# Last block of a gated feed-forward layer: quarters of 256 columns in a program of its own, and one store a block

## The edit

Block 7's feed-forward gets instructions of its own on PE, ACT, DVE and POOL, and the result of every block is stored with one transfer.

- `res` of block 6 is formed after DVE has written `hblk` of block 7, and no longer before it.
- The hidden row's scaling and rounding `ha` moves from ACT to DVE. The transposes of the residual (`x1k`) come before those of `hq` on PE.
- Gate and up are four quarters of 256 columns, with a PSUM bank for each product but two that share one in turn. ACT's sigmoids and squares and POOL's products with `lnw` work on quarters; the last quarter's product with `lnw` is on DVE.
- The sum of squares is one reduction of four columns on DVE. `c_avg` is formed ahead as `c_gu2 * c_mean` on POOL, and `c_var` is one operation on DVE. Only the power -0.5 stays on POOL; `c_norm`, `c_va`, `c_vinv`, `c_vs`, `c_vrnd` are all on DVE.
- Of the rounding, quarters 0 and 1 are on DVE and 2 and 3 on ACT. Transposes, copies and down products go by quarters.

```diff
--- before.py
+++ after.py
@@ -177,6 +177,7 @@
         sq = sb("sq", [P, 512], BF16)
         ssq = sb("ssq", [P, 2], F32)
         vmax = sb("vmax", [P, 4], F32)
+        ssq4 = sb("ssq4", [P, 4], F32)
         vt = w0[2][:, I:2 * I]
         vq = sb("vq", [P, I], BF16)
         vqT = sb("vqT", [P, IC, P], BF16)
@@ -233,6 +234,7 @@
         out_ok, hneg_ok, hist_ok = sem("out_ok"), sem("hneg_ok"), sem("hist_ok")
         kl_ok, va_ok, cout_ok, cm_ok, hblk_ok, mrs_ok, ms16_ok = (
             sem(n) for n in ("kl_ok", "va_ok", "cout_ok", "cm_ok", "hblk_ok", "mrs_ok", "ms16_ok"))
+        hv3_ok, vt_ok = sem("hv3_ok"), sem("vt_ok")
         grow_ok, zpad_ok, ncopy_ok = sem("grow_ok"), sem("zpad_ok"), sem("ncopy_ok")
         wnd_ok, wnu_ok = sem("wnd_ok"), sem("wnu_ok")
 
@@ -286,6 +288,14 @@
         def gate_cols(par, u):
             at = (par * STEPS + u) * GC
             return slice(at, at + GC)
+
+        LAST = NBLK - 1
+        TG_BANK = [psA_bank[0], pk[0], pk[2], psB_bank[0]]
+        TU_BANK = [psA_bank[1], pk[1], pk[3], psA_bank[0]]
+        tsig = [sig[:, 0:256], sig[:, 256:512], sig0[:, 0:256], sig0[:, 256:512]]
+
+        def quarter(t, q):
+            return t[:, 256 * q:256 * q + 256]
 
         W1_STEP = [9, 10, 11, 12, 13, 16, 17, 18, 19, 20, 22, 24]
         w1_bank = [(psA_bank if c < 5 else psB_bank)[c % 2] for c in range(12)]
@@ -335,15 +345,14 @@
             def store(blk, at):
 
                 sp.wait_ge(res_ok, blk + 1)
-                for b in range(B):
-                    sp.dma_start(out[b, bass.ds(at, STEPS), :], res[b * STEPS:(b + 1) * STEPS, :]).then_inc(out_ok, 16)
+                sp.dma_start(out[:, at:at + STEPS, :], res[:, :]).then_inc(out_ok, 16)
 
             store(0, 0)
             for i in range(NBLK // 2 - 1):
                 store(i * 2 + 1, i * (2 * STEPS) + STEPS)
                 store(i * 2 + 2, i * (2 * STEPS) + 2 * STEPS)
             store(NBLK - 1, (NBLK - 1) * STEPS)
-            sp.wait_ge(out_ok, 16 * B * NBLK)
+            sp.wait_ge(out_ok, 16 * NBLK)
 
 
         @block.gpsimd
@@ -465,7 +474,20 @@
                 pool_block(i * 2 + 1, True, True)
                 pool_block(i * 2 + 2, True, True)
             pool_block(NBLK - 1, False, True)
-            pool_block(NBLK, False, True)
+            pool.wait_ge(hdiv_ok, NBLK)
+            nc.gpsimd.tensor_tensor(c_g[:, :], c_inv[:, :], wmean[:, 0:1], ALU.mult).then_inc(fcoef_ok, 1)
+            nc.gpsimd.tensor_tensor(c_u[:, :], c_inv[:, :], wmean[:, 1:2], ALU.mult).then_inc(fcoef_ok, 1)
+            pool.wait_ge(fcoef_ok, LAST * 8 + 2)
+            nc.gpsimd.tensor_tensor(c_gu[:, :], c_g[:, :], c_u[:, :], ALU.mult).then_inc(fcoef_ok, 1)
+            pool.wait_ge(fcoef_ok, LAST * 8 + 3)
+            nc.gpsimd.tensor_tensor(c_gu2[:, :], c_gu[:, :], c_gu[:, :], ALU.mult).then_inc(fcoef_ok, 1)
+            pool.wait_ge(fcoef_ok, LAST * 8 + 4)
+            nc.gpsimd.tensor_tensor(c_avg[:, :], c_gu2[:, :], c_mean[:, :], ALU.mult).then_inc(cm_ok, 1)
+            for q in range(3):
+                pool.wait_ge(hu_ok, LAST * 4 + q + 1)
+                nc.gpsimd.tensor_tensor(quarter(hv, q), quarter(hg, q), quarter(lnw, q), ALU.mult).then_inc(hv_ok, 1)
+            pool.wait_ge(fcoef_ok, LAST * 8 + 6)
+            nc.gpsimd.tensor_tensor(c_rstd[:, :], c_var[:, :], negh[:, :], ALU.pow).then_inc(fcoef_ok, 1)
 
 
         @block.scalar
@@ -677,8 +699,31 @@
                 act_block(i * 2 + 1, 1, True, True)
                 act_block(i * 2 + 2, 0, True, True)
             act_block(NBLK - 1, 1, False, True)
-            for u in range(STEPS):
-                act_ffn(u, NBLK - 1)
+            act_ffn(11, LAST)
+            act_ffn(6, LAST)
+
+            def tail_sigmoid(q):
+                act.wait_ge(g1_ps, LAST * 2 + q + 1)
+                act.wait_ge(fcoef_ok, LAST * 8 + 1)
+                nc.scalar.activation(tsig[q], quarter(TG_BANK[q], 0), ACT.Sigmoid, scale=c_g[:, :]).then_inc(sig_ok, 1)
+
+            def tail_square(q):
+                act.wait_ge(hu_ok, LAST * 4 + q + 1)
+                nc.scalar.activation(quarter(yc, q), quarter(hg, q), ACT.Square, accum_out=ssq4[:, q:q + 1]).then_inc(ssq_ok, 1)
+
+            tail_sigmoid(0)
+            tail_sigmoid(1)
+            tail_sigmoid(2)
+            tail_square(0)
+            tail_sigmoid(3)
+            for q in range(1, 4):
+                tail_square(q)
+            act.wait_ge(vscale_ok, NBLK)
+            for q in range(2, 4):
+                nc.scalar.activation(quarter(vt, q), quarter(hv, q), ACT.Identity, bias=magic[:, :], scale=c_vrnd[:, :]).then_inc(vrnd_ok, 1)
+            for q in range(4):
+                act.wait_ge(vqT_ps, LAST * 2 + q + 1)
+                nc.scalar.copy(flat(vqT[:, 2 * q:2 * q + 2, :]), pk[q][:, 0:P].bitcast(BF16)).then_inc(vqT_ok, 1)
 
 
         @block.tensor
@@ -1000,8 +1045,40 @@
                 pe_block(i * 2 + 1, 1, True, True)
                 pe_block(i * 2 + 2, 0, True, True)
             pe_block(NBLK - 1, 1, False, True)
-            for u in range(STEPS):
-                pe_ffn(u, NBLK - 1, 1, False)
+            pe_ffn(1, LAST, 1, False)
+            pe_ffn(10, LAST, 1, False)
+            pe_ffn(5, LAST, 1, False)
+            pe.wait_ge(hqT_ok, NBLK)
+            for q in range(4):
+                for bank, w, done in ((TG_BANK[q], w1gT, g1_ps), (TU_BANK[q], w1uT, u1_ps)):
+                    if q == 3 and done is u1_ps:
+                        pe.wait_ge(hg_ok, LAST * 4 + 1)
+                    for c in range(KC):
+                        mm = nc.tensor.matmul(quarter(bank, 0), hqT[:, c, :], quarter(w[:, c], q), start=(c == 0), stop=(c == KC - 1))
+                    mm.then_inc(done, 1)
+
+            def tail_transpose(q):
+                pe.wait_ge(vq_ok, LAST * 2 + q + 1)
+                for i in range(2):
+                    c = 2 * q + i
+                    mm = nc.tensor.transpose(pk[q][:, 64 * i:64 * i + 64].bitcast(BF16), vq[:, c * P:(c + 1) * P], identb[:, :])
+                mm.then_inc(vqT_ps, 1)
+
+            def tail_down(q):
+                pe.wait_ge(vqT_ok, LAST * 2 + q + 1)
+                for c in range(2 * q, 2 * q + 2):
+                    mm = nc.tensor.matmul(psB_bank[1][:, H:2 * H], vqT[:, c, :], w1dT[:, c, :], start=(c == 0), stop=(c == IC - 1))
+                if q == 3:
+                    mm.then_inc(y_ps, 1)
+
+            tail_transpose(0)
+            tail_transpose(1)
+            tail_transpose(2)
+            pe.wait_ge(x1k_ok, NBLK)
+            tail_down(0)
+            tail_transpose(3)
+            for q in range(1, 4):
+                tail_down(q)
 
 
         @block.vector
@@ -1336,7 +1413,7 @@
                 if at == 63:
                     dve.wait_ge(y_ps, blk + 1)
                     dve.wait_ge(cout_ok, blk + 1)
-                    wait(dve, out_ok, blk * (16 * B))
+                    wait(dve, out_ok, blk * 16)
                     dve.wait_ge(x1k_ok, blk + 1)
                     v.scalar_tensor_tensor(res[:, :], psB_bank[1][:, H:2 * H], c_out[:, :], x1k[:, :], ALU.mult, ALU.add).then_inc(res_ok, 1)
 
@@ -1351,6 +1428,8 @@
                         select(1, b)
 
             def dve_slot(u, mid, blk, par, ffn0, ffn1):
+                if blk == LAST and u == STEPS - 1 and not mid:
+                    return
                 first = ffn1 and u == 2
                 if first:
                     dve_ffn(u, mid, blk - 1, 1 - par)
@@ -1432,9 +1511,69 @@
                 dve_block(i * 2 + 1, 1, True, True)
                 dve_block(i * 2 + 2, 0, True, True)
             dve_block(NBLK - 1, 1, False, True)
-            for u in range(STEPS):
-                for mid in (True, False):
-                    dve_ffn(u, mid, NBLK - 1, 1)
+            dve_ffn(0, True, LAST, 1)
+            dve_ffn(31, False, LAST - 1, 0)
+            dve_ffn(1, False, LAST, 1)
+            dve_ffn(2, True, LAST, 1)
+            dve_ffn(2, False, LAST, 1)
+            dve.wait_ge(hrec_ok, NBLK)
+            v.tensor_scalar(ha[:, :], psB_bank[0][:, 0:H], c_s[:, :], MAGIC, ALU.mult, ALU.add).then_inc(hrnd_ok, 1)
+            dve_ffn(4, True, LAST, 1)
+
+            def tail_gate(q):
+                dve.wait_ge(sig_ok, LAST * 2 + q + 1)
+                v.tensor_tensor(quarter(hg, q), tsig[q], quarter(TG_BANK[q], 0), ALU.mult).then_inc(hg_ok, 1)
+                dve.wait_ge(hg_ok, LAST * 4 + q + 1)
+                dve.wait_ge(u1_ps, LAST * 2 + q + 1)
+                v.tensor_tensor(quarter(hg, q), quarter(hg, q), quarter(TU_BANK[q], 0), ALU.mult).then_inc(hu_ok, 1)
+
+            def tail_max(q):
+                if q < 3:
+                    dve.wait_ge(hv_ok, LAST * 2 + q + 1)
+                else:
+                    dve.wait_ge(hv3_ok, 1)
+                v.tensor_reduce(vmax[:, q:q + 1], quarter(hv, q), AX.X, ALU.max, apply_absolute_value=True).then_inc(vmax_ok, 1)
+
+            tail_gate(0)
+            tail_gate(1)
+            tail_max(0)
```

(37 more changed lines are left out.)

## What the kernel has to compute

```python
# x: (4, 256, 256)
x = x + mx_ffn(topk_mask(fside, cond, x))          # layer 0: block-scaled gated FFN on a 0/1 mask
hs = gru_scan(cond, x)                             # layer 1: GRU over 256 time steps, strictly in order
def bit_linear(x, w):                              # 8-bit rows times ternary weights
    return einsum('bsh,oh->bso', act_quant(x), weight_quant(w))
h = silu(bit_linear(hs, w_gate)) * bit_linear(hs, w_up)     # 1024 wide
h = ln_weight * h * rsqrt(mean(h * h, -1) + 1e-6)
x = x + bit_linear(h, w_down)
# act_quant: s = 127 / max(max|row|, 1e-5); clip(round(x * s), -128, 127) / s
```

## The kernel as it stood

| | us |
|---|---|
| time, median of 3 runs (lowest to highest) | 584.49 (582.68 to 585.27) |
| the profiled execution's own time | 585.28 |
| its span in the profile | 583.6 |
| PE busy | 459.2 (79%) |
| DVE busy | 439.4 (75%) |
| ACT busy | 307.4 (53%) |
| POOL busy | 88.0 (15%) |

### Its profile

How to read it: one execution, slowest core, us unless ns; L and a number is a source line. 1 busy time by engine, 2 the same in 40 slices (tenths; PEclk the granted TensorE clock), 3 DMA queues, 4 the chain that set the end, 5 groups by cost and what they waited for, 6 DMA issues and landing times.

```text
span 583.6 us, 24261 instructions
## 1 busy us (share of the span) xinstructions
PE 459.2 (79%) x9741; PEld 369.0 (63%) x9741; DVE 439.4 (75%) x2309; ACT 307.4 (53%) x1572; POOL 88.0 (15%) x194
## 2 busy tenths in 40 slices
PE   2000775755879999999999999999999999977762
PEld 2000564544669878867876887788678778866541
DVE  4999989998887688668758866875886687557543
ACT  4269886663456355545644554564455456444423
POOL 2040000010030006003200500320050032002002
PEclk9555556555655555555555555555555555555557
DMA  8404100000000000000000000000000000000000
GB/s 301 168 1 146 71 2 1 3 1 1 3 3 3 3 3 4 3 13 3 4 3 12 4 3 11 4 3 3 12 3 4 12 4 3 4 12 3 4 11 9
DMA packets 8329, 12.58 MB, mean 22 GB/s; under 512 B 764, under 2 KB 6936, under 8 KB 8216
## 3 DMA queue, kind: packets, MB, share of 16 engines
q1 hardware_dynamic: 8072, 10.50, 5.3%
q10 hardware_dynamic: 144, 0.52, 0.2%
HBM read 9.98 MB, written 1.05 MB: 19 GB/s over the span
## 4 chain that ended last, share of the span: by engine, by line
PE 67%; DVE 18%; ACT 8%; issue 4%; DMA 1%; POOL 1%; SPq 0%; POOLq 0%; DVEq 0%; ACTq 0%
PE pk L924 38%; PE psA L827 8%; PE psA L766 7%; PE psA L695 4%; DVE hpart L1380 3%; PE psB L801 2%; PE psB L699 2%; ACT cnt_sb L507 2%; PE psB L884 1%; ACT rrow L627 1%; DVE pk L1375 1%; ACT wq L498 1%; PE psB L792 1%; ACT zrow L629 1%; DVE mxa L1050 1%
## 5 line engine op out<-in xcount | busy, mean ns | idle before, releaser
L924 PE MATMUL pk<-hpart,whi 128*128 128x4 f16 (+1 forms) x5120 | 226.9, 167 | 0.0
L924 PE MATMUL pk<-hpart,wlo 128*128 128x4 f16 x3072 | 186.9, 168 | 24.3 <-DVE hpart L1380 19.2
L924 PEld LDWEIGHTS pk<-hpart,wlo 128*128 128x128 f16 x3072 | 142.6, 105 | 92.1 <-DVE hpart L1380 89.5
L924 PEld LDWEIGHTS pk<-hpart,whi 128*128 128x128 f16 x5120 | 195.7, 103 | 0.0
L627 ACT ACTIVATE rrow<-pk 128x8 f32<-128x8 f32 x256 | 46.3, 181 | 138.0 <-PE pk L924 136.2
L1375 DVE TENSOR_TENSOR_SCAN pk<-rrow,pk 128x24 f32<-128x24 f32 x256 | 54.2, 212 | 70.2 <-ACT rrow L627 58.6
L629 ACT ACTIVATE zrow<-pk 128x8 f32<-128x8 f32 x256 | 46.1, 180 | 63.0 <-PE pk L924 63.0
L1380 DVE TENSOR_TENSOR_SCAN hpart<-zrow,pk 128x24 f16<-128x24 f32 x256 | 52.1, 203 | 30.3 <-ACT pk L631 29.6
L695 PE MATMUL psA<-onesb,hit 128*128 128x1 bf16 x512 | 30.1, 169 | 45.9 <-DVE hit L1096 45.8
L827 PE MATMUL psA<-x1buf,wih 128*128 128x128 f32 x184 | 64.2, 459 | 0.5 <-DVE x1buf L1415 0.5
L695 PEld LDWEIGHTS psA<-onesb,hit 128*128 128x128 bf16 x512 | 23.5, 107 | 51.0 <-issue 43.5
(11 more groups left out here) (244 smaller groups left out, 751.5 us busy)
## 6 DMA issues: line engine op xcount, KB each, us to landing
w_g<-in_L_ffn_w_gate_dram SPq DMA_DIRECT2D x2, 1024.0 KB, 6.2
w_u<-in_L_ffn_w_up_dram SPq DMA_DIRECT2D x2, 1024.0 KB, 7.4
w_d<-in_L_ffn_w_down_dram SPq DMA_DIRECT2D x2, 1024.0 KB, 8.0
xs<-in_x_dram SPq DMA_DIRECT2D x4, 256.0 KB, 6.1
out_dram<-res SPq DMA_DIRECT2D x32, 32.0 KB, 1.6
whh<-in_L_cond_W_hh_dram SPq DMA_DIRECT2D x1, 768.0 KB, 9.7
wih<-in_L_cond_W_ih_dram SPq DMA_DIRECT2D x1, 768.0 KB, 10.9
cond_bc<-in_cond_dram ACTq DMA_DIRECT2D x1, 512.0 KB, 4.8
```

The source lines that it names most:

```text
L924: mm = nc.tensor.matmul(o, lhsT, rhs, start=False, stop=(last is not None and k == KC - 1), skip_group_check=True)
```

## Forecast, written ahead of the run

The GRU's steps bound the kernel until about 561 us; the change acts on the 22.5 us chain behind them. Terms 0.4 + 0.15 + 0.3 + 1.3 + 0.3 + 1.1 = 3.55 us saved give 580.9 us, range 579.0 to 582.8.

## Measured

The kernel needs nearly the same time, 0.44% less.

The new kernel takes 582.07 us (median of 5 runs, 580.58 to 582.5), the old one 584.49 us beside it (median of 5, 582.68 to 585.27). The ratio is 0.9956, with a 95% interval of 0.9936 to 0.9975. That is 2.42 us less by the medians and about 2.6 us less by the ratio. The new time lies in the predicted range (579.0 to 582.8), 1.2 us above the predicted 580.9, and the change of 0.44% falls into the class "within 0.5%", to which the prediction gave 0.31; it gave 0.66 to "faster by over 0.5%".

The account below looks back on a forecast made before the run.

Parts of the forecast that it names:

- the sixth, the store: End of the last block: one store issued at 580.3 us replaces four issued 0.42 us apart; 1.1 us saved.
- a shorter way from the gated values to the row's factor: Last up product to end of `c_vrnd`: 4.0 us becomes about 2.7 us; 1.3 us saved, the largest term.
- the last product's quarter on VectorE: Within the row factor's stretch: a quarter on DVE takes 0.3 to 0.4 us, against POOL's 1.27 us over 512 columns.
- Head, from the copy of the last state to the first gate product: Start of block 7's feed-forward: `res` of block 6 moved behind `hblk` saves 0.4 us, `ha` on DVE 0.15 us.
- The rounding of the hidden row on VectorE: At the head, `ha` moves from ACT, 0.57 us, to DVE, estimated 0.42 us; 0.15 us saved.
- Gating: Gate and up: first sigmoid after two products instead of four, still paced by sixteen products and DVE's eight operations; 0.3 us saved.
- Rounding to the last result: From `c_vrnd` to the down products: quarters on two engines start 0.6 us sooner, last transposes take 0.3 us; 0.3 us net.
- The other side, about 585.5 us: Last block: DVE becomes the tail's bottleneck, small quarters cost nearly what halves did, single store lands late; no separate chance given.

## Review

### Why the prediction was right in its direction and range, and too high in its gain

The kernel got 2.42 us faster by its medians (584.49 to 582.07 us; ratio 0.9956, interval 0.9936 to 0.9975), and the stretch behind the last GRU step 2.49 us shorter (22.63 to 20.14 us). The forecast was 3.55 us less, added up from six terms. Five of them gave 2.93 us together where 2.45 us were forecast, and the sixth, the store, cost 0.44 us where it was to save 1.1 us. The store's error alone would have put the time at about 582.5 us; what the other five gave beyond their forecast hid a part of it, and that part is luck.

**Main cause of the gain: a shorter way from the gated values to the row's factor.** This stage, from the start of the last square to the start of the rounding, fell from 4.12 to 2.75 us, 1.37 us, against 1.3 us forecast. With the small factors alone put back on GpSimd the stage took 3.49 us, so 0.74 us are their move to VectorE with two operations fewer: 0.57 us between the sum of squares and the power of -0.5, where the two operations went, and only 0.17 us behind the power. The rest can be read from the two traces: from the start of the last square to the start of the sum `c_ss` it took 1.27 us before and 0.67 after. Squaring a quarter instead of a half gives 0.22 of these 0.60 us. The other 0.38 are a queue: before, the squares were read out at 571.87 us, but `c_ss` on GpSimd stood behind the 1.27 us product with the norm's weight and started 0.54 us later; now it is VectorE's and starts 0.16 us after the read-out. The forecast had the size right and one of its reasons wrong: it counted the last product's quarter on VectorE as part of the gain. With that product back on GpSimd the stage took 2.63 us, 0.12 us less than with it on VectorE, because on GpSimd it runs beside the power's inputs and isn't what the power waits for.

**The step that failed: one store was to save 1.1 us and costs 0.44 us.** The forecast took the single store to start where the first of four had started and to land in nearly the time of one of them, 1.8 us after its issue began, because only the issues (0.42 us apart) seemed to set the end. It landed about 3.3 us after: its issue took 0.54 us and SyncE then waited 2.8 us for it. From the start of the last `res` to the end of the span it is 3.80 us with four stores and 4.24 us with one. With four stores put back into the new kernel it was 3.74 us, and with one store put into the old kernel 4.24 us, and the old kernel's time rose by 0.13% (ratio 1.0013, interval 1.0003 to 1.0023). The reason is the destination's shape. Its outer size is 4 (the batch), and 128 packets of 1 KB took 1.8 us, at 95 GB/s for most of the second half, with 4 closing packets (those under 512 B); written to 128 rows in a line, the same bytes took 0.5 us at up to 378 GB/s, with 16 closing packets, and the stretch 2.60 us. The four old stores had 16 closing packets each. Taking one closing packet for each DMA engine used, the transfer went through four engines instead of sixteen; the mean busy share of the sixteen engines fits that, 0.23 and 0.26 in the two parts of the slow transfer and 0.74 in the fast one. The Trainium skill, page "DMA: Bandwidth & Descriptors", section "Why a DMA increments its semaphore by 16 and not by 1", says that the number of engines is the largest up to 16 that divides the outer sizes of both sides: for 4 rows of batch against 128 partitions that is 4, for the old 32 against 32 it is 16. The counts of closing packets (4, 16 a store, and 16) agree.

**Head, from the copy of the last state to the first gate product: 0.55 us forecast, 0.35 us measured.** Moving the previous block's result behind `hblk` took its 0.39 us out of the chain, but `hblk` then starts 0.19 us after the start of the last state's copy and is itself 0.46 us of the chain where it was 0.37, so 0.27 us remain. The rounding of the hidden row on VectorE took 0.49 us, not the estimated 0.42, against 0.57 on ScalarE: 0.08 us.

**Gating: 0.3 us forecast, 0.61 us measured.** The stage, from the first gate product to the last square, went from 5.83 to 5.22 us. The forecast had the stage still paced by sixteen products at the low clock and by VectorE's eight operations. The quarters let TensorE run on, where in the old kernel its second half waited for the first half's gating; the first sigmoid (0.47 us over 256 columns, 0.69 over 512) starts after two products. The sixteen products were done at 566.34 us, at a granted clock of 0.50, and the last square started 1.63 us later, behind VectorE. VectorE's queue held more than the eight operations: two of the row's maxima stand between them.

```profile
565.96 0.47 ACT L708 ACTIVATE sig<-psB,c_g 128x256 f32<-128x256 f32 x1
...
566.74 0.41 DVE L1535 TENSOR_REDUCE vmax<-w_d 128x1 f32<-128x256 f32 x1
...
567.07 0.41 DVE L1525 TENSOR_TENSOR w_u<-sig,psB 128x256 f32<-128x256 f32 x1
```

The last quarter's sigmoid and products were ready by 566.43 us, and its gating started at 567.07, behind the maximum of an earlier quarter. An estimate from these starts is that the two maxima hold the gating up by at most 0.6 us. No run moved them or took this stage apart, so the split of the 0.61 us stays open.

**Rounding to the last result: 0.3 us forecast, 0.60 us measured.** The first down product came 0.80 us sooner and the last transposes between the down products took 0.20 us back, as forecast in kind. With all of the rounding on ScalarE the stage took 4.59 us, as long as the old 4.54: the gain is VectorE's half of the rounding, which also frees ScalarE for the copies of the transposed quarters.

**The other side, about 585.5 us:** the forecast's strongest way to a slower kernel was VectorE as the bottleneck of the last block together with a single store that lands late. It came in part. The store did land late, and VectorE is busy for most of 564 to 572 us (1.93, 1.90, 1.75 and 1.86 us of each 2 us) and, as the rows above show, sets the pace in the gating's second half. But the stages that it works in still got shorter by 0.61, 1.37 and 0.60 us. The one delay by its queue that a run shows is 0.12 us, the wait of the sum behind the last product and a maximum. The chance of 0.66 for more than 0.5% rested on the store's 1.1 us: without that term the sum would have been 2.45 us, 0.42%.

### What to carry to other kernels

Before several stores are joined into one, compare the outer sizes on both sides: a destination whose outer size is a small batch makes one large transfer slower than several whose rows lie in a line, and here the count of packets under 512 B in the profile told the two apart (4 against 16). In a serial tail, the operations behind the last large one count one by one: look for an operation that stands in its engine's queue behind a large one it doesn't need, and fold ahead what is known early. When work is cut into pieces to overlap stages, see which engine has both stages in its queue; here the pieces gained nothing until a second engine took half of the first stage.

### What the runs showed of the hardware that was not expected

- One transfer of 128 KB took 1.8 us of data movement with 4 packets under 512 B (to a destination whose outer size is 4) and 0.5 us with 16 (to 128 rows in a line); its issue on SP took 537 ns and 333 ns.
- The start of the first GRU step varied from 146.2 to 148.7 us between profiled executions of programs that are alike up to there, while the 256 steps took 412.3 us between first and last state in the old and the new kernel, and 412.2 to 412.7 us in the six variants. So most of the scatter of these executions is ahead of the steps, and effects below 1 us are read better from the stretch that they act on than from the total.
- The granted clock was at 2.4 GHz while TensorE stood idle (1.00 of full speed in 570 to 572 us before, 0.98 in 568 to 570 us after), and back at 1.2 GHz (0.50) before the down products ran, in both kernels (in 574 to 576 us before, in 570 to 572 us after); the eight down products took 1.89 us before, and 0.59 and 1.29 us in two parts after.
